# A graph layer on one core: the first phase of the kernel in another order

**Profiler page.** The page is one execution under the profiler, slowest core; times in us unless marked ns, Lnnn a source line. Parts: engine busy times, 40 slices in busy tenths (PEclk is TensorE's granted clock), DMA queues, the critical chain, the costliest instruction groups (busy, mean ns, idle before and its releaser), DMA issues.

```text
span 993.0 us, 20654 instructions
## 1 busy us (share of the span) xinstructions
PE 912.2 (92%) x7810; PEld 758.3 (76%) x7810; DVE 831.4 (84%) x1040; ACT 188.1 (19%) x370; POOL 515.1 (52%) x740
## 2 busy tenths in 40 slices
PE   3775766599999999999999999999999999999996
PEld 1332333288888888888888888888888888888885
DVE  5666664589998989989898889888999889889995
ACT  4656656410100100000000000000000000000000
POOL 4687767544454454554555554544554555555430
PEclk9989889799999999999999999999999999999998
DMA  6255311699999999999999999999999999999931
GB/s 196 65 123 139 111 52 43 130 196 220 204 202 197 190 185 202 191 196 193 192 186 199 193 193 192 192 187 190 192 200 191 195 193 187 197 193 196 189 74 32
DMA packets 93142, 168.73 MB, mean 170 GB/s; under 512 B 10304, under 2 KB 11200, under 8 KB 93120
## 3 DMA queue, kind: packets, MB, share of 16 engines
q0 software_dynamic: 69632, 134.23, 74.5%
q1 hardware_dynamic: 23488, 34.23, 12.0%
HBM read 285.87 MB, written 16.78 MB: 305 GB/s over the span
## 4 chain that ended last, share of the span: by engine, by line
PE 80%; ACT 9%; DVE 8%; issue 1%; POOL 1%; DMA 0%; SPq 0%; DVEq 0%; ACTq 0%; POOLq 0%
PE acc_a L581 45%; PE acc_b L581 23%; PE acc_c L581 11%; DVE forms L435 4%; ACT work L346 3%; ACT work L339 3%; ACT forms L361 3%; DVE stage L430 2%; ACT ring L354 1%; PE acc_a L571 1%; DMA ring<-in_L_gnn_weight_dram 0%; POOL forms L263 0%; SPq L192 0%; DVE ring L482 0%; DVE wmax L440 0%
## 5 line engine op out<-in xcount | busy, mean ns | idle before, releaser
L581 PE MATMUL acc_a<-forms,ring 128*128 128x256 f16 x4096 | 489.8, 273 | 3.5 <-ACT ring L354 3.5
L581 PEld LDWEIGHTS acc_a<-forms,ring 128*128 128x128 f16 x4096 | 400.4, 98 | 52.0 <-ACT ring L354 4.0
L278 POOL DMA_DIRECT2D stage<-in_adj_dram x256 | 148.9, 583 | 248.0 <-DVE ring L477 224.3
L581 PE MATMUL acc_b<-forms,ring 128*128 128x257 f16 (+1 forms) x2048 | 267.0, 273 | 0.0
L581 PEld LDWEIGHTS acc_b<-forms,ring 128*128 128x128 f16 x2048 | 200.1, 98 | 25.0
L477 DVE STREAM_TRANSPOSE ring<-stage 128x1024 uint32<-128x1024 uint32 x128 | 155.7, 1217 | 34.1 <-PE acc_c L581 34.1
L482 DVE TENSOR_TENSOR ring<-ring 128x2048 f16<-128x2048 f16 x128 | 165.6, 1294 | 4.4
L381 ACT ACTIVATE work<-acc_a 128x512 f32<-128x512 f32 x64 | 38.3, 598 | 674.2 <-PE acc_a L581 674.2
L474 DVE STREAM_TRANSPOSE ring<-stage 128x1024 uint32<-128x1024 uint32 x128 | 158.4, 1237 | 1.3 <-DVE ring L485 0.4
L581 PE MATMUL acc_c<-forms,ring 128*128 128x257 f16 x1024 | 133.8, 273 | 0.0
L485 DVE TENSOR_TENSOR ring<-ring 128x1024 f16<-128x1024 f16 x128 | 114.4, 894 | 4.4
(11 more groups left out here) (64 smaller groups left out, 507.5 us busy)
## 6 DMA issues: line engine op xcount, KB each, us to landing
stage<-in_adj_dram POOLq DMA_DIRECT2D x256, 512.0 KB, 8.9
stage<-in_x_dram SPq DMA_DIRECT2D x64, 128.0 KB, 3.0
out_dram<-stage SPq DMA_DIRECT2D x64, 128.0 KB, 2.1
work<-out_dram SPq DMA_DIRECT2D x128, 64.0 KB, 2.1
out_dram<-work SPq DMA_DIRECT2D x128, 64.0 KB, 1.7
ring<-in_L_gnn_weight_dram SPq DMA_DIRECT2D x2, 128.0 KB, 2.7
ring<-in_L_gnn_weight_dram SPq DMA_DIRECT2D x1, 256.0 KB, 4.4
biasb<-in_L_gnn_bias_dram SPq DMA_DIRECT2D x1, 128.0 KB, 3.4
```

Source lines behind the costliest of these rows:

```text
L278: pool.dma_start(stage[K * q:K * q + K, slot], adj_v[p, y, q]).then_inc(staged[slot], 16)
L581: last = nc.tensor.matmul(acc[to], ring_e[:, b, left, w, :, e], forms[:, 2 * (8 * y + w0 + w) + e, right, 0:width], start=(fresh and c == ...
```

**Old kernel.**

- median of the runs: 994.19 us
- the profiled execution: 994.68 us, span 993.0 us
- first phase, to the first matmul of L581: 198.1 us of the span
- second phase: 794.9 us
- PE busy in the whole span: 912.2 us (92%)
- DVE / POOL / ACT busy: 831.4 / 515.1 / 188.1 us

**Reference program.**

```python
h   = relu(layernorm(x))                      # x: 8192 x 256, float32
a   = adj                                     # 8192 x 8192, 0 or 1
x1  = (a @ h) / a.sum(axis=1, keepdims=True)
out = x + concat([x1, h], axis=1) @ weight + bias     # weight: 512 x 256
```

**Patch.** The seven forms, their sums and their split into float16 parts are the same. What is different:

- The table of steps: right_sums moves to s - 2, high_forms to s - 3, low_forms to s - 4; norm_stats from s + 7 to s + 9. There are two more steps at the start and two at the end. The transposes, weigh, make_z, take_g, relu, high_part and low_part keep theirs.
- The order within a step: ACT now does copy_hT, relu, high_forms, take_g; DVE make_z, high_part, recip_std, low_forms, norm_stats; POOL low_part, norm_scale, right_sums.
- gt has three buffers (GB) and lies in work; hf has three (HB) and lies in ring, as does hT.
- Variance, root, reciprocal and norm_scale are done for two batches (eight tiles) at once from batch 2 on, and for one batch each at first (GROUPS, NORM_AT).
- right_sums has three instructions in place of four: the order of the forms is another, so that one instruction takes two differences from the same subtrahend. take_g is one activation in place of two.
- DVE prepares chunk (0, 0) at step 29 and chunk (0, 1) at step 33.
- combine, in the second phase, has six instructions as before, on the same numbers of elements in another order.

```diff
-    STATS, NORM, RELU, HIGH, LOW, TRANS, EVAC, SPLIT = 7, 5, 4, 3, 3, 1, -1, -2
-    STEPS = range(-STATS, NQ - SPLIT)
+    HB = 3
+    GB = 3
+    STATS, RELU, HIGH, LOW, TRANS, EVAC, SUMS, TOP, REST = 9, 4, 3, 3, 1, -1, -2, -3, -4
+    STEPS = range(-STATS, NQ - REST)
+    GROUPS = [(0, 1), (1, 2)] + [(b, b + 2) for b in range(2, NB, 2)]
+    NORM_AT = {2 * b1 - STATS: g for g, (b0, b1) in enumerate(GROUPS)}
+    GROUP_OF = [g for g, (b0, b1) in enumerate(GROUPS) for b in range(b0, b1)]
     LOAD_AT = {8: 0, 27: 1}
-    FILL_AT = 28
+    FILL_AT = {29: 0, 33: 1}
...
-    B11, T3, T2, T4, B22, B21, T1 = range(7)
+    B11, T1, B22, B21, T3, T2, T4 = range(7)
+    B12 = -1
+    HP = 780
...
-        hf = work[:, 0:8 * F].rearrange("p (n u f) -> p n u f", n=4, u=2)
-        hT = work[:, 8 * F:12 * F].bitcast(fp16).rearrange("p (n e c a k) -> p n e c a k", n=2, e=2, c=FC, a=2)
...
+        hf = h_ring[:, 0:2 * HB * F].rearrange("p (n u f) -> p n u f", n=HB, u=2)
+        hT = h_ring[:, 6 * F:10 * F].bitcast(fp16).rearrange("p (n e c a k) -> p n e c a k", n=2, e=2, c=FC, a=2)
...
+        gt = work[:, 0:8 * GB * H].rearrange("p (n s f) -> p n s f", n=GB, s=8)
...
-        hp = forms[:, :, :, :].rearrange("p t s f -> p t (s f)")[:, :, 0:4 * F].rearrange("p t (u f) -> p t u f", u=2)
...
+        hp = forms[:, :, :, :].rearrange("p t s f -> p t (s f)")[:, :, HP:HP + 4 * F]\
+            .rearrange("p t (u f) -> p t u f", u=2)
...
-            step(4, eng.tensor_tensor(cb[:, 5:7], cb[:, 4:5].broadcast_to([P, 2, H]), pc[:, M5:M7 + 1, 0:H], ALU.add))
-            step(5, eng.tensor_tensor(cb[:, 1:3], cb[:, 5:7], pc[:, M3:M4 + 1, 0:H], ALU.add))
-            eng.tensor_tensor(cb[:, 3], cb[:, 6], pc[:, M5, 0:H], ALU.add).then_inc(combined, 1)
+            step(4, eng.tensor_tensor(cb[:, 5], cb[:, 4], pc[:, M7, 0:H], ALU.add))
+            step(5, eng.tensor_tensor(cb[:, 1:4:2], cb[:, 4:6], pc[:, M5:M5 + 1, 0:H].broadcast_to([P, 2, H]),
+                                      ALU.subtract))
+            eng.tensor_tensor(cb[:, 1:3], cb[:, 1:6:4], pc[:, M3:M4 + 1, 0:H], ALU.add).then_inc(combined, 1)
...
-            sp.wait_ge(gz_done, NQ)
+            sp.wait_ge(form_ready, NQ)
...
-                pool.wait_ge(stats_v, b + 1)
+            def norm_scale(g):
+
+                b = slice(*GROUPS[g])
+                pool.wait_ge(stats_v, g + 1)
                 step(pool.tensor_scalar(mneg[:, b], mv[:, b, :, 0], -1.0, None, ALU.mult))
-                pool.wait_ge(recip_ready, b + 1)
+                pool.wait_ge(recip_ready, g + 1)
...
-                g = gt[:, j % 2]
-                step(pool.tensor_tensor(g[:, T3 + 1], g[:, B22 + 1], g[:, 0], ALU.subtract))
-                step(pool.tensor_tensor(g[:, T2 + 1], g[:, T3 + 1], g[:, B11 + 1], ALU.add))
-                step(pool.tensor_tensor(g[:, T4 + 1], g[:, B21 + 1], g[:, T2 + 1], ALU.subtract))
-                pool.tensor_tensor(g[:, T1 + 1], g[:, 0], g[:, B11 + 1], ALU.subtract).then_inc(t_ready, 1)
+                g = gt[:, j % GB]
+                step(pool.tensor_tensor(g[:, T1 + 1:T3 + 2:T3 - T1], g[:, B11 + 1:B22 + 2:B22 - B11],
+                                        g[:, 0:1].broadcast_to([P, 2, H]), ALU.subtract))
+                step(pool.tensor_tensor(g[:, T2 + 1], g[:, B22 + 1], g[:, T1 + 1], ALU.add))
+                pool.tensor_tensor(g[:, T4 + 1], g[:, B21 + 1], g[:, T2 + 1], ALU.subtract).then_inc(t_ready, 1)
...
-                if 0 <= s + EVAC < NQ:
-                    right_sums(s + EVAC)
                 if 0 <= s + LOW < NQ:
                     low_part(s + LOW)
-                if (s + NORM) % 2 == 0 and 0 <= s + NORM < NQ:
-                    norm_scale((s + NORM) // 2)
+                if s in NORM_AT:
+                    norm_scale(NORM_AT[s])
+                if 0 <= s + SUMS < NQ:
+                    right_sums(s + SUMS)
...
-                after(act, h_ready, j - 3)
+                act.wait_ge(norm_ready, GROUP_OF[b] + 1)
+                after(act, h_ready, j + 1 - HB)
...
-                after(act, form_ready, j - 1)
-                dst = gt[:, j % 2].rearrange("p s f -> p (s f)")
-                for u in range(2):
-                    last = nc.scalar.activation(dst[:, 5 * u * H:5 * u * H + FO], p_gz[j % 2][:, u, 0:FO], ACT.Copy,
-                                                scale=DOWN / SCALE)
-                last.then_inc(g_out, 1)
+                after(act, form_ready, j + 1 - GB)
+                nc.scalar.activation(gt[:, j % GB, 0:6].rearrange("p (u s) f -> p u (s f)", u=2)[:, :, 0:FO], p_gz[j % 2][:, :, 0:FO], ACT.Copy,
+                                     scale=DOWN / SCALE).then_inc(g_out, 1)
...
-                if (s + NORM) % 2 == 0 and 0 <= s + NORM < NQ:
-                    sqrt_var((s + NORM) // 2)
-                if 0 <= s + EVAC < NQ:
-                    take_g(s + EVAC)
+                if s in NORM_AT:
+                    sqrt_var(NORM_AT[s])
                 if 0 <= s + TRANS < NQ:
                     copy_hT(s + TRANS)
                 if 0 <= s + RELU < NQ:
                     act.wait_ge(wscale_ready, 1)
                     nc.scalar.activation(wparts[:, 0], wsb.rearrange("p c s f -> p c (s f)"), ACT.Copy,
                                          scale=wscale[:, 0:1]).then_inc(w_high, 1)
-                if 0 <= s + SPLIT < NQ:
-                    high_forms(s + SPLIT)
+                if 0 <= s + TOP < NQ:
+                    high_forms(s + TOP)
+                if 0 <= s + EVAC < NQ:
+                    take_g(s + EVAC)
...
-                    nc.vector.tensor_scalar(var[:, b], mv[:, b, :, 1], EPS, None, ALU.add).then_inc(stats_v, 1)
-
-            def recip_std(b):
-                dve.wait_ge(std_ready, b + 1)
+                    g0, g1 = GROUPS[GROUP_OF[b]]
+                    if b == g1 - 1:
+                        nc.vector.tensor_scalar(var[:, g0:g1], mv[:, g0:g1, :, 1], EPS, None, ALU.add)\
+                          .then_inc(stats_v, 1)
...
-                if (s + NORM) % 2 == 0 and 0 <= s + NORM < NQ:
-                    recip_std((s + NORM) // 2)
+                if s in NORM_AT:
+                    recip_std(NORM_AT[s])
+                if 0 <= s + REST < NQ:
+                    low_forms(s + REST)
                 if 0 <= s + STATS < NQ:
                     norm_stats(s + STATS)
-                if 0 <= s + SPLIT < NQ:
-                    low_forms(s + SPLIT)
-                if s == FILL_AT:
-                    dve.wait_ge(w_ready, 1)
-                    chunk(0, 0, 0)
+                if s in FILL_AT:
+                    dve.wait_ge(w_ready if FILL_AT[s] == 0 else gz_done, 1 if FILL_AT[s] == 0 else NQ)
+                    chunk(0, FILL_AT[s], 0)
 
             def pair(p, r, at):
 
                         finish(p - 1)
                     chunk(p, c, r)
 
-            dve.wait_ge(gz_done, NQ)
             dve.wait_ge(form_ready, NQ)
-            pair(0, 0, 1)
+            pair(0, 0, 2)
```

More of the change, by code:

```diff
@@ L80, in graph_layer_kernel @@
         stats = sb("stats", [P, 2, XB, 6], fp32)
-        r1 = sb("r1", [P, NB, XB], fp32)
         xb = [stage[:, 1 + r // 4].rearrange("p n c -> p (n c)").bitcast(fp32)
               .rearrange("p (r u e f) -> p r u e f", r=4, u=2, e=2)[:, r % 4] for r in range(XR)]
[L85 to L93, removed]
-        hf = work[:, 0:8 * F].rearrange("p (n u f) -> p n u f", n=4, u=2)
-        hT = work[:, 8 * F:12 * F].bitcast(fp16).rearrange("p (n e c a k) -> p n e c a k", n=2, e=2, c=FC, a=2)
-        hp = forms[:, :, :, :].rearrange("p t s f -> p t (s f)")[:, :, 0:4 * F].rearrange("p t (u f) -> p t u f", u=2)
+        w_ring = ring[:, 0].rearrange("p s c -> p (s c)").bitcast(fp32)
+        wsb = w_ring[:, 0:4 * F].rearrange("p (c s f) -> p c s f", c=FC, s=2)
+        ones = w_ring[:, 4 * F:4 * F + P]
+        spread = w_ring[:, 4 * F + P:4 * F + 2 * P]
+        h_ring = ring[:, 1].rearrange("p s c -> p (s c)").bitcast(fp32)
+        hf = h_ring[:, 0:2 * HB * F].rearrange("p (n u f) -> p n u f", n=HB, u=2)
+        hT = h_ring[:, 6 * F:10 * F].bitcast(fp16).rearrange("p (n e c a k) -> p n e c a k", n=2, e=2, c=FC, a=2)
+        wparts = h_ring[:, 10 * F:14 * F].bitcast(fp16).rearrange("p (a c f) -> p a c f", a=2, c=FC)
+        gt = work[:, 0:8 * GB * H].rearrange("p (n s f) -> p n s f", n=GB, s=8)
+        small = work[:, 8 * GB * H:28 * H].rearrange("p (n b i) -> p n b i", n=8, b=NB)
+        _, var, mneg, std, r0, rs, nb, r1 = [small[:, n] for n in range(8)]
+        hp = forms[:, :, :, :].rearrange("p t s f -> p t (s f)")[:, :, HP:HP + 4 * F]\
+            .rearrange("p t (u f) -> p t u f", u=2)
         pc = work[:, 0:7 * 257].rearrange("p (s f) -> p s f", s=7)
@@ L248, in _ @@
             pool.wait_ge(consts, 1)
-            def norm_scale(b):
-                pool.wait_ge(stats_v, b + 1)
+            def norm_scale(g):
+                b = slice(*GROUPS[g])
+                pool.wait_ge(stats_v, g + 1)
```

(48 more changed lines are left out.)

**After the run.** Change in run time: -4.1%.

The changed kernel takes 953.32 us (median of 4 runs, 951.68 to 954.58) for 994.17; the ratio is 0.959, with a 95% interval of 0.9569 to 0.9611. The forecast was 956. The profiled execution has a span of 950.0 us for 993.0, and all of the 43.0 us are in the first phase.

The account below looks back on a forecast made before the run. A ring of waits bounds the first phase; once cut, POOL's work shared with two DVE instructions sets 4.35 us a step. First phase 159.6 for 198.1 us, gain 38.5, so 956 us; range 940 to 970 (8 in 10).

Parts of the forecast that it names:

- The ring: First phase: low_forms, make_z, take_g, copy_hT, relu, high_forms wait in a ring, 5.59 us a step; the new order cuts it.
- rival D: First phase: another wait closes the ring at 5.59 us a step, so 990 us, or 992 to 995; chance 0.05.
- POOL and two instructions of DVE share one resource: First phase: POOL's work and DVE's low_forms and high_part take turns, 3.24 + 1.09 + 0.41 = 4.74 us a step.
- Rival A: First phase: no shared resource worth the name, engines' own sums decide, 3.5 us a step, 937 us; chance 0.15.
- Rival C: First phase: every DVE instruction shuts POOL out once both are always busy, 6.3 us a step, 1000 us; chance 0.03.
- The size of a step: First phase, steps 3 to 22: 4.35 us a step, bounds 4.2 and 4.9, 1.24 less than before.
- the saving at hand-overs: Between POOL and DVE: four edges a step save 0.4 to 0.6 us; 0.4 was taken off 4.74.
- Rival B: First phase: hand-overs save nothing, DVE and POOL take turns with gaps, 4.9 us a step, 970 us; chance 0.22.
- Three steps at ACT's pace: Start of first phase: three steps without POOL's full load at ACT's 3.39 us each, reaching 36.3 us.
- The first adjacency load: POOL at step 8: the load adds 4 x 0.583 = 2.3 us, as POOL has no idle time for it.
- Steps 22 to 28: Late first phase: statistics and norm_scale over, 3.92 us a step, six times 23.5 in all, reaching 144.8 us.
- The tail: End of first phase: chunk (0, 0) costs 4.9 us on DVE, make_z(29) at 151.5, PE starts the second phase at 159.6.

Follow-up runs that it names:

- forms_psum: Changed kernel with low_forms reading its first input from PSUM instead of gt in SBUF, low parts wrong (time probe only): 932.93 us, ratio 0.9396.
- forms_sbuf: Changed kernel with low_forms reading 128 columns repeated seven times from gt in SBUF, low parts wrong (time probe only): 952.35 us, ratio 0.9584.
- scales_dve_late_chunk: Changed kernel with norm_scale's instructions on DVE instead of POOL, and chunk (0, 0) prepared at step 32 instead of 29: 947.68 us, ratio 0.9535.

**Why the prediction was right, and where its terms were off.**

- **The ring is what bounded, and the order cuts it:** shown, for the order together with its third buffer. With the old order the ring is back at 5.36 us a step, and with the new one POOL has hardly any idle time left; rival D fell.
- **POOL and two instructions of DVE share one resource:** shown for low_forms by the pair forms_psum and forms_sbuf, 19.4 us apart; for high_part the traces show it waiting (0.83 us for 0.41), and no run took it away. Rival A, by which they would be independent, fell with the pair. By the Trainium skill's Advanced Engine Details and Errata (VectorE Performance Modes) alone, low_forms would not count. The Trainium skill's GPSIMD Engine Reference (Key points) names two SBUF inputs, and the pair agrees with it: 952.35 us with two, 932.93 with one. Rival C, every DVE instruction in conflict, fell: make_z (0.74 at 82.28) and the first sum beside it (0.72 at 82.30) keep their length, and a statistics instruction takes 0.41 us on average between 40 and 120 us, for 0.40 before.
- **The size of a step:** 4.35 was forecast; the block of four measured 16.16 us, 4.04. POOL's own terms were right: low_part and sums take 2.86 us in forms_psum (85.46 to 88.32, the end of the last sum) for 2.81, and the scales (5.27 - 3.64) / 4 = 0.41 a step for 0.43. The term that was mis-sized is the saving at hand-overs: 3.64 - 2.86 = 0.78 is what low_forms and high_part add to a step, where 1.50 - 0.40 = 1.10 had been put. So 0.72 of their 1.50 us is saved, not 0.40. The rows of POOL from 82.30 on tell where: low_forms costs the third sum 0.73 us (1.18 for 0.45) of its 1.09, high_part the second sum 0.10 (0.56 for 0.46) of its 0.41. Rival B, in which nothing is saved, fell.
- **Three steps at ACT's pace:** 36.3 was forecast for make_z(3), 34.95 measured. Not ACT's 3.39 us but PE sets the pace there: weigh and the transposes follow each other without a pause, and weigh begins at 26.01, 29.05 and 32.09, 3.04 us apart.
- **The first adjacency load:** from step 3 to 22 the steps take 80.14 us; 85.0 was forecast with the load. A block with the load (59.43 to 78.46 for make_z(9) to (13)) takes 19.03, 2.9 more than 16.16, for 2.3.
- **Steps 22 to 28:** 23.54 us for 23.5 forecast, by luck: two errors cancelled. Five of the six steps take 3.4 to 3.7 us, where 3.92 had been put. The other, make_z(24) to (25), takes 5.75 (122.09 to 127.84): the row scales were taken to be over by then, and POOL makes the last set from 118.82 to 121.41.
- **The tail:** 14.8 us were forecast from make_z(28) to the second phase, 16.5 came. Up to make_z(29) it was 8.22 for 6.7: low_forms took 1.85 us for 1.09, and from its end to make_z(29), with the chunk, 5.70 passed for 4.9. The chunk's place on DVE was taken to bound the tail; scales_dve_late_chunk shows that it does not. The second adjacency load, costed at nothing, falls here and not before step 28: POOL starts it from 137.88 to 140.24, and by the chain read in that run, which the trace of the changed kernel has too, weigh(30) begins behind it, at 145.42.
- **Start and second phase:** make_z(0) at 25.84 for 26.1; the second phase 794.9 us, as before.

In sum the first phase ended 4.5 us before the forecast: 4.9 from steps 3 to 22, 1.1 from the three steps before and 0.3 from the start, less 1.7 lost in the tail. The median is 2.7 us below the forecast, inside the likeliest case's own 950 to 964. That is in part luck: the step itself, 4.04, lies below the 4.2 to 4.5 of that case, and the late tail made up for some of it.

**What to carry to other kernels.**

When no engine is full, find the ring of waits, and cut it by letting each engine do an older step's work behind the newer one's; the next bound is then likely the fullest engine, and it is to be priced with what it shares, not alone. Here GpSimd's work and two VectorE instructions shared a resource, low_forms with its two SBUF inputs the dearer of them. Adding their times as if one engine did both gave too much, 4.74 us a step for 4.04 measured; GpSimd's own work alone, 3.24, gave too little. Sparing the fullest engine paid more once the ring was cut, 14.5 us here for 10 before.

**What the runs showed that was not expected.**

Moving one of two inputs of a VectorE instruction from SBUF to PSUM freed 19.4 us in all (952.35 to 932.93, in two kernels that leave out the true low parts), with its own time the same, 1.08 us for the 1.09 that it takes alone. A VectorE instruction of eight columns took 1.07 us behind a GpSimd instruction that had started 0.1 us earlier; two others of the same form, L421 and L422, took 0.19 and 0.17 us. And PE, with less idle time between its matmuls, kept a granted clock of 0.98 between 40 and 120 us (busy for 62.9 of 80 us), where it was 0.89 between 40 and 170 in the kernel before (89.7 of 130 us); the twelve matmuls of weigh took 2.75 us in nearly every step.
